# Output stage of a graph attention layer: tiles in sets of four, x loaded in the stage before, bias added by GpSimd

### What does this kernel compute?

```python
h = jnp.maximum(_layernorm(x, axis=-1), 0.0)            # x: 6250 nodes x 128
ni, nj = h[src], h[dst]                                   # 100000 edges
hidden = ni @ ni_w.T + ni_b + (nj @ nj_w.T + nj_b) + (edge_attr @ e_w.T + e_b)
hidden = jnp.where(hidden >= 0, hidden, 0.2 * hidden).reshape(E, 8, 16)
attn_logits = jnp.einsum('ehd,hd->eh', hidden, attn_proj)
ex = jnp.exp(attn_logits - segment_max(attn_logits, src)[src])
denom = segment_sum(ex, src)
messages = concat([nj, edge_attr], -1) @ msg_w.T + msg_b
agg = segment_sum(messages.reshape(E, 8, 16) * (ex / denom[src])[..., None], src)
out = x + agg.reshape(6250, 128) @ out_w.T + out_b
```

### Which lines change?

The load of x moves from the start of `output` to the start of `sums`, into a buffer that is free there, ahead of the message loads on SyncE's queue, and its padding is cleared by VectorE at that point. In `output` every step takes a set of four tiles (the last set has two) with one semaphore increment for each, from two buffers that hold a set. The bias is added to x by GpSimd, and TensorE's one-row matmul is gone. The reciprocals are written to a bank of PSUM and read from there. Each set is stored by itself. The loops are unrolled in the program.

```diff
--- before.py
+++ after.py
@@ -167,6 +167,7 @@
         t.meet()
         maxima(nc, pl, t)
         t.meet()
+        t.xs = t.node_a
         sums(nc, pl, t)
         t.meet()
         output(nc, pl, t)
@@ -1406,6 +1407,8 @@
             sems, ("msg_loaded", "one_s_ready", "exp_ready", "wm_ready", "tile_summed"))
         added = sem("added")
         lane_ready = sem("lane_ready")
+        x_loaded = sem("x_again")
+        x_cleared = sem("x_cleared")
         BANKS = 4
         lane_ps = t.psum[:, BANKS, 0:P]
 
@@ -1415,6 +1418,12 @@
             @block.sync
             def _(sp):
                 rows_of = OfUnits(nc, sp, "row_s", t.unit_row, pl.E)
+                xv = t.xs[:, :].rearrange("p (t f) -> p t f", f=D)
+                sp.dma_start(xv[:, 0:pl.WHOLE_N, :], t.x[0:pl.WHOLE_N * P, :].rearrange(
+                    "(t p) f -> p t f", p=P)).then_inc(x_loaded, 16)
+                sp.wait_ge(x_cleared, 1)
+                sp.dma_start(xv[0:pl.REST_N, pl.WHOLE_N, :],
+                             t.x[pl.WHOLE_N * P:pl.N, :]).then_inc(x_loaded, 16)
 
                 def load(i, u):
                     starts = rows_of.of_group(i, u)
@@ -1422,6 +1431,7 @@
                     load_units(t, sp, starts, range(0, Q, 2), u, msg, H2, D, loaded)
 
                 staggered(sp, N_IT, [(0, load)], W)
+                sp.wait_ge(x_loaded, 32)
 
             @block.scalar
             def _(act):
@@ -1476,6 +1486,7 @@
             def _(dve):
                 v = nc.vector
 
+                v.memset(t.xs[:, pl.WHOLE_N * D:pl.NT * D], 0.0).then_inc(x_cleared, 1)
                 dve.wait_ge(lane_ready, 1)
                 v.memset(t.nodes_flat[:, :], 0.0).then_inc(added, Q * (BANKS - 1))
 
@@ -1501,8 +1512,8 @@
 
 def output(nc, pl, t):
     D, H, HD, WM, NT = pl.D, pl.H, pl.HD, pl.WM, pl.NT
-    V = pl.V
-    N_IT = NT // V
+    SETS = [(first, min(J, NT - first)) for first in range(0, NT, J)]
+    B = 2
     with ExitStack() as ctx:
         def sb(name, shape, dt=F32):
             return ctx.enter_context(nc.sbuf_tensor(name, shape, dt))
@@ -1510,105 +1521,107 @@
         def sem(name):
             return t.semaphore(name)
 
-        def sems(name):
-            return [sem(f"{name}{u}") for u in range(V)]
-
-        inv = sb("inv", [P, NT, H])
-        xs = sb("xs", [P, NT * D])
-        mean = sb("mean", [P, U, D])
-        mean_t = sb("mean_t", [P, U, D])
-        x_loaded = sem("x_again")
-        x_cleared = sem("x_cleared")
+        mean = sb("mean", [P, B, J * D])
+        mean_t = sb("mean_t", [P, B, J * D])
+        weight = sb("weight", [P, NT * H])
         order = sem("out_order")
-        mean_ready, mean_turned, mean_t_ready, projected, out_ready = map(
-            sems, ("mean_ready", "mean_turned", "mean_t_ready", "out_projected", "out_ready"))
-        stored = sem("out_stored")
-        turn_ps = [t.psum[:, u % U, 0:D] for u in range(V)]
-        proj_ps = [t.psum[:, 2 + u % U, 0:D] for u in range(V)]
-        xv = xs[:, :].rearrange("p (t f) -> p t f", f=D)
+        mean_ready, mean_turned, mean_t_ready, projected, biased, out_ready, stored = map(
+            sem, ("mean_ready", "mean_turned", "mean_t_ready", "out_projected", "x_biased",
+                  "out_ready", "out_stored"))
+        turn_ps = [t.psum[:, k, :] for k in range(B)]
+        proj_ps = [t.psum[:, B + k, :] for k in range(B)]
+        inv_ps = t.psum[:, 2 * B, 0:NT * H]
+        xv = t.xs[:, :].rearrange("p (t f) -> p t f", f=D)
+        nodes = t.nodes_flat[:, :].rearrange("p (t f) -> p t f", f=WM)
 
         with nc.Block() as block:
             @block.sync
             def _(sp):
-                sp.dma_start(xv[:, 0:pl.WHOLE_N, :], t.x[0:pl.WHOLE_N * P, :].rearrange(
-                    "(t p) f -> p t f", p=P)).then_inc(x_loaded, 16)
-                sp.wait_ge(x_cleared, 1)
-                sp.dma_start(xv[0:pl.REST_N, pl.WHOLE_N, :],
-                             t.x[pl.WHOLE_N * P:pl.N, :]).then_inc(x_loaded, 16)
-
-                def store(i):
-                    for u in range(V):
-                        sp.wait_ge(out_ready[u], i + 1)
-                    sp.dma_start(t.out[ds(i * (V * P), V * P), :].rearrange("(t p) f -> p t f", p=P),
-                                 xs[:, ds(i * (V * D), V * D)].rearrange("p (t f) -> p t f", f=D)
-                                 ).then_inc(stored, 16)
-
-                rounds = pl.WHOLE_N // V
-                repeat(sp, rounds, store)
-                for u in range(V):
-                    sp.wait_ge(out_ready[u], N_IT)
-                last_stores = 0
-                if pl.WHOLE_N > rounds * V:
-                    sp.dma_start(t.out[rounds * V * P:pl.WHOLE_N * P, :].rearrange(
-                        "(t p) f -> p t f", p=P), xv[:, rounds * V:pl.WHOLE_N, :]).then_inc(stored, 16)
-                    last_stores += 1
-                if pl.REST_N:
-                    sp.dma_start(t.out[pl.WHOLE_N * P:pl.N, :],
-                                 xv[0:pl.REST_N, pl.WHOLE_N, :]).then_inc(stored, 16)
-                    last_stores += 1
-                sp.wait_ge(stored, 16 * (rounds + last_stores))
+                stores = 0
+                for k, (first, n) in enumerate(SETS):
+                    sp.wait_ge(out_ready, k + 1)
+                    whole = min(n, pl.WHOLE_N - first)
+                    if whole > 0:
+                        sp.dma_start(t.out[first * P:(first + whole) * P, :].rearrange(
+                            "(t p) f -> p t f", p=P), xv[:, first:first + whole, :]).then_inc(stored, 16)
+                        stores += 1
+                    if first <= pl.WHOLE_N < first + n and pl.REST_N:
+                        sp.dma_start(t.out[pl.WHOLE_N * P:pl.N, :],
+                                     xv[0:pl.REST_N, pl.WHOLE_N, :]).then_inc(stored, 16)
+                        stores += 1
+                sp.wait_ge(stored, 16 * stores)
+
+            @block.gpsimd
+            def _(pool):
+                for first, n in SETS:
+                    nc.gpsimd.tensor_tensor(xv[:, first:first + n, :], xv[:, first:first + n, :],
+                                            under(t.out_bias[:, :], n), ALU.add).then_inc(biased, 1)
 
             @block.tensor
             def _(pe):
-                def turn(i, u):
-                    pe.wait_ge(mean_ready[u], i + 1)
-                    wait_back(pe, mean_t_ready, i, u, U)
-                    nc.tensor.transpose(turn_ps[u], mean[:, u % U, :], t.ident[:, :]).then_inc(mean_turned[u], 1)
-
-                def project(i, u):
-
-                    wait_back(pe, out_ready, i, u, U)
-                    nc.tensor.matmul(proj_ps[u], t.ones[0:1, :], t.out_bias[0:1, :],
-                                     start=True, stop=False)
-                    pe.wait_ge(mean_t_ready[u], i + 1)
-                    nc.tensor.matmul(proj_ps[u], mean_t[:, u % U, :], t.w_out[:, :],
-                                     start=False, stop=True).then_inc(projected[u], 1)
-
-                staggered(pe, N_IT, [(0, turn), (1, project)], V)
+                def turn(k, n):
+                    pe.wait_ge(mean_ready, k + 1)
+                    if k >= B:
+                        pe.wait_ge(mean_t_ready, k - B + 1)
+                    for j in range(n):
+                        last = nc.tensor.transpose(turn_ps[k % B][:, j * P:(j + 1) * P],
+                                                   mean[:, k % B, j * D:(j + 1) * D], t.ident[:, :])
+                    last.then_inc(mean_turned, 1)
+
+                def project(k, n):
+                    pe.wait_ge(mean_t_ready, k + 1)
+                    if k >= B:
+                        pe.wait_ge(out_ready, k - B + 1)
+                    for j in range(n):
+                        last = nc.tensor.matmul(proj_ps[k % B][:, j * D:(j + 1) * D],
+                                                mean_t[:, k % B, j * P:(j + 1) * P], t.w_out[:, :],
+                                                start=True, stop=True)
+                    last.then_inc(projected, 1)
+
+                for k, (first, n) in enumerate(SETS):
+                    turn(k, n)
+                    if k:
+                        project(k - 1, SETS[k - 1][1])
+                project(len(SETS) - 1, SETS[-1][1])
 
             @block.scalar
             def _(act):
-                def copy_turned(i, u):
-                    act.wait_ge(mean_turned[u], i + 1)
-                    wait_back(act, projected, i, u, U)
-                    nc.scalar.copy(mean_t[:, u % U, :], turn_ps[u]).then_inc(mean_t_ready[u], 1)
-
-                staggered(act, N_IT, [(0, copy_turned)], V)
+                for k, (first, n) in enumerate(SETS):
+                    act.wait_ge(mean_turned, k + 1)
+                    if k >= B:
+                        act.wait_ge(projected, k - B + 1)
+                    nc.scalar.copy(mean_t[:, k % B, 0:n * P], turn_ps[k % B][:, 0:n * P]).then_inc(mean_t_ready, 1)
 
```

(46 more changed lines are left out.)

### Where does the old version spend its time?

The page is one execution under the profiler, slowest core; times in us unless marked ns, Lnnn a source line. Parts: engine busy times, 40 slices in busy tenths (PEclk is TensorE's granted clock), DMA queues, the critical chain, the costliest instruction groups (busy, mean ns, idle before and its releaser), DMA issues. The chain is left out here.

```text
span 2182.5 us, 56169 instructions
## 1 busy us (share of the span) xinstructions
PE 1765.9 (81%) x15339; PEld 1432.2 (66%) x15340; DVE 1297.7 (59%) x3298; ACT 906.2 (42%) x1589; POOL 1381.2 (63%) x1698
## 2 busy tenths in 40 slices
PE   0553988888888888888888399999999948888878
PEld 0222766666666666666666299999999837777755
DVE  3984655555555555555555145555555678888832
ACT  0100434343434343433434178888888712222211
POOL 0000777777777777777777567777777737777700
PEclk9986999999999999999999799999999969999955
DMA  3111555555555555555555255555555347777721
GB/s 93 67 53 39 187 179 177 182 179 181 177 183 175 183 176 182 178 183 176 181 178 180 89 140 124 125 126 125 125 124 125 88 121 195 193 195 194 180 71 47
DMA packets 358180, 320.56 MB, mean 147 GB/s; under 512 B 35946, under 2 KB 304556, under 8 KB 358146
## 3 DMA queue, kind: packets, MB, share of 16 engines
q1 hardware_dynamic: 258290, 184.34, 31.7%
q0 software_dynamic: 37632, 105.65, 13.2%
q10 hardware_dynamic: 62224, 30.16, 5.5%
HBM read 204.39 MB, written 116.00 MB: 147 GB/s over the span
## 5 line engine op out<-in xcount | busy, mean ns | idle before, releaser
L824 POOL DMA_INDIRECT sorted_rows<-rows,place x784 | 784.0, 1000 | 248.7 <-issue 185.6
L929 PE MATMUL psum<-w_edge,feat_t 128*128 128x256 f32 x1568 | 478.5, 387 | 0.0
L874 ACT COPY rows<-psum 128x1024 f32<-128x1024 f32 x196 | 198.5, 1013 | 571.1 <-DMA sorted_rows<-rows,place 357.6
L935 PE MATMUL psum<-windows,dst_hot_t 128*128 128x256 bf16 x2352 | 395.8, 276 | 0.0
L1109 PE MATMUL psum<-half,ident 128*128 128x128 f32 x1792 | 392.6, 301 | 0.0
L1154 POOL TENSOR_TENSOR hid<-hid,attn 128x512 f32<-128x512 f32 x224 | 285.2, 1273 | 132.3 <-DVE hid L1174 132.3
L935 PEld LDWEIGHTS psum<-windows,dst_hot_t 128*128 128x128 bf16 x2352 | 227.4, 97 | 128.4 <-issue 1.1
L1467 PE MATMUL psum<-wm,one_s 128*128 128x136 f32 x1792 | 267.5, 293 | 46.5 <-DVE one_s L1484 41.6
L1452 POOL TENSOR_TENSOR wm<-msg,wm 128x512 f32<-128x512 f32 x224 | 235.9, 1058 | 93.4 <-ACT wm L1430 89.9
L1174 DVE SCALAR_TENSOR_TENSOR hid<-psum,hid 128x512 f32<-128x512 f32 x224 | 155.0, 692 | 235.3 <-ACT hid L1134 235.3
L1467 PEld LDWEIGHTS psum<-wm,one_s 128*128 128x128 f32 x1792 | 224.2, 191 | 89.7 <-issue 74.2
(11 more groups left out here) (167 smaller groups left out, 2753.6 us busy)
## 6 DMA issues: line engine op xcount, KB each, us to landing
half<-sorted_rows SPq DMA_DIRECT2D x448, 132.0 KB, 2.6
feat<-in_edge_attr SPq DMA_DIRECT2D x195, 256.0 KB
msg<-sorted_rows ACTq DMA_DIRECT2D x224, 128.0 KB, 3.4
msg<-sorted_rows SPq DMA_DIRECT2D x224, 128.0 KB, 3.4
windows<-dst_table SPq DMA_DIRECT2D x196, 128.0 KB, 2.1
sorted_rows<-rows,place POOLq DMA_INDIRECT x784
dst_table<-bm_out SPq DMA_DIRECT2D x50, 128.0 KB, 1.7
out<-xs SPq DMA_DIRECT2D x4, 640.0 KB
```

The lines of the kernel that those rows point to most:

```text
L824: nc.gpsimd.indirect_dma_start(out=t.rows[:, :], out_offset=bass.IndirectOffsetOnAxis(ap=place[:, u, j:j + 1], axis=0), in_=rows[:, u, j * ...
L874: nc.scalar.copy(rows_view(u), prod_view(u)).then_inc(rows_ready[u], 1)
L929: last = nc.tensor.matmul(to, feat_t[:, u % 2, j * P:(j + 1) * P], t.w_edge[:, :], start=True, stop=not near)
L935: last = nc.tensor.matmul(to, dst_hot_t[:, u % 2, j * P:(j + 1) * P], part, start=False, stop=k == 2)
```

### How fast was the old version?

| | |
|---|---|
| time, median of 3 (lowest to highest) | 2187.97 us (2185.05 to 2188.51) |
| profiled execution, its own time | 2184.51 us |
| its span | 2182.5 us |
| TensorE busy / loading weights | 1765.9 us (81%) / 1432.2 us (66%) |
| VectorE busy | 1297.7 us (59%) |
| GpSimd busy | 1381.2 us (63%) |
| ScalarE busy | 906.2 us (42%) |
| mean granted TensorE clock | 0.947 |
| first message load of `sums` issued | 1769.3 us from the start of the span |
| transfer of x in `output` issued | 2081.05 us from the start of the span |
| last addition to x in `output` begins | 2176.28 us from the start of the span |

### Did it help?

The kernel now needs 2.7% less time.

The changed kernel takes 2128.77 us (median of 4, 2127.79 to 2130.48) beside 2187.76 us for the kernel before in the same runs: ratio 0.9733, 95% interval 0.9717 to 0.9750, so 59 us or 2.7% less. The profiled execution has a span of 2125.9 us, against 2182.5 us, and a mean granted clock of 0.965, against 0.947.

What follows compares the result with a forecast made beforehand. TensorE was taken to bound the output stage. From 2188 us, 66 us of gain and 12 us of delay gave 2134 us at the full clock, 2148 at half; it predicted 2137 us, range 2123 to 2154.

Steps and rivals of the forecast that it cites:

- TensorE bounds the output stage, at half clock: Output stage, kernel before: TensorE busy without a gap from 2130 to 2176 us at clock 0.50, 1.65 us a tile.
- Weight loads will run ahead, as no wait stands between the four matmuls of a set: Output stage: weight loads run ahead of matmuls within a set, 0.23 us a record at clock 0.50 instead of 0.36.
- The denser work will bring the clock up: Output stage: denser work resembles the sums, whose clock rose, so it rises from 0.50 here too; chance two in three.
- The set was put at 1.8 us at the full clock: Output stage, TensorE: a set of four tiles takes 1.8 us if the clock rises, the stage about 26 us.
- the 1.2 us for eight records of projections: Output stage, TensorE: eight records take about 1.2 us at the risen clock, a figure taken from the sums.
- the 2134 us of the full clock: Whole kernel if the clock rises in the output stage: 2188 - 66 + 12 = 2134 us.
- the 2148 of half: Whole kernel if the output stage stays at clock 0.50: 2148 us, with that stage ending about 51 us earlier.
- At the half clock a set was put at 2.1 us of projections and 1.1 of transpositions: Output stage at clock 0.50: these costs for a set, some 40 us of TensorE for the stage.
- The early load of x costs about 12 us in the sums: Start of the sums: x stands ahead of the messages on one queue, some 12 us of delay, hardly made up later.
- The way to end slower was that the sums stay at 0.50 after the longer stall (2275 us): Sums: 224 groups at the low clock add about 130 us, giving 2275 us; chance of ending slower 0.02.
- GpSimd's additions stay ahead and cost nothing: Output stage: GpSimd's additions, near 1.06 us for each 128x512, stay ahead.
- The last store, a further 1 us: End of the output stage: the smaller last store gives a further 1 us.

### Why was the prediction right, and where its reason was wrong?

The main cause of the 59 us is that the one-row bias matmuls left TensorE. Put back alone, with everything else of the change kept, they made the kernel take 2189.2 us. So the sets of four and the early load of x brought nothing that shows while those matmuls stayed. Conversely, in the kernel before, a bias matmul with 128 rows in place of the one-row matmul brought 2143.64 us instead of 2183.89 with no other change. What counts is that one-row and full matmuls took turns: at the granted clock of 0.50 a tile took 1.65 us with them and 1.07 us with full rows, and only without the turns did the clock rise to 1.00.

- **TensorE bounds the output stage, at half clock.** Right. The chain of waits ran through it at 1.65 us a tile. In the changed kernel it runs at 0.37 us a tile, and a set of four takes 1.46 us.
- **Weight loads will run ahead, as no wait stands between the four matmuls of a set.** This step failed. With the bias matmuls in sets of four and no wait between them each matmul still took 0.72 us at the clock of 0.50. Without them the loads ran ahead: eight records of projections took 1.90 us. A one-row matmul beside a full one was the obstacle, not the semaphore. The changed kernel with sets of one tile took 2135.89 us, so the sets add about 7 us of gain, and part of that is GpSimd's, whose additions of single tiles (0.46 us each) set the pace there until 2115 us. The forecast of the faster loads held all the same, as the change took away the one-row matmuls and the waits together; that is luck.
- The Trainium skill, TensorE: Matmul & The Clock Gate, section "The mechanism", says in its list of what overlaps that a weight load overlaps running matmuls only when the row group differs; ahead of that list it also has the load pulled ahead when it goes to the background weight buffer. The traces differ from the first and fit the second as far as full rows go: loads of 128 rows followed 128-row matmuls with no idle time ahead of them. The loads that stood idle, for 0.22 us each, were those where one row and 128 rows alternated.
- **The denser work will bring the clock up.** The outcome was right: 1.00 from 2110 to 2120 us in the changed kernel, where it had been 0.50 for 80 us. The likeness drawn to the sums was right too, but what made the work dense was the end of the alternation. The clock also rose with sets of one tile, with x loaded late (0.90 over 16 us, after a wait of 10.5 us), with one one-row matmul of 512 columns for each set, and in the kernel before with full rows for the bias. It stayed at 0.50 only where one-row and full matmuls took turns.
- **How the gain divides.** A set with alternating bias matmuls took 6.64 us at 0.50 (eight matmuls of 0.72 and 0.85 for the transpositions). The changed kernel's early sets took about 2.75 us at 0.50 (1.90 and 0.85), its later ones 1.46 at 1.00. By these, worked out in this order, three quarters of what a set saves are the matmuls and their exposed loads (3.9 us), and one quarter the clock (1.3 us). No run had alternating matmuls at 1.00, so the other order cannot be worked out.
- **The set was put at 1.8 us at the full clock.** It measured 1.46. The term that was too large is the 1.2 us for eight records of projections, which took 0.89. The row of the sums that it came from has 0.99 us of weight loads and, ahead of them, 0.25 us of idle time that VectorE ended; here no such wait stood ahead of the projections. Over twelve and a half sets the difference is 4.3 us, about half of the 8 us by which the predicted time of 2137 us was too high; another 3 us is that 2137 leaned from the 2134 us of the full clock towards the 2148 of half.
- **At the half clock a set was put at 2.1 us of projections and 1.1 of transpositions.** The forecast's own 0.23 us a record gives 1.8 and 0.9, and the changed kernel's first sets took 1.90 and 0.85. So the 2148 us of the half clock was some 5 us too high.
- **The early load of x costs about 12 us in the sums.** Right: 11.8 us. SyncE's first message load was issued 10.8 us after ScalarE's, behind x, and GpSimd's idle time ahead of the sums ended after 42.1 us with a message, where it had ended after 28.9 us with the exponentials. That the queue's order is the cause, not the bytes, is shown by x loaded in 24 parts among the messages: 2116.58 us, with the sums about as long as before (312.5 us against 311.9). What the prediction did not draw from this is that the early load as a whole brought nothing clear of noise: x loaded late in the changed kernel took 2124.54 us (ratio 0.9700 to 0.9732 to the kernel before, against 0.9717 to 0.9750 with the early load).
- **The way to end slower was that the sums stay at 0.50 after the longer stall (2275 us).** By its own figures the addition is 121 us (224 groups by 0.54), not 130. It did not happen: the clock was at 0.50 while TensorE stood idle until 1790 us, 0.76 on average over the next 10 us and 1.00 from there.
- **GpSimd's additions stay ahead and cost nothing.** Nearly. They took a median of 1.26 us, not 1.06, and never ended a wait in the changed kernel, but VectorE's first pass of the stage, which began beside the first of them, took 1.46 us where it had taken 0.30 (below).
- **The last store, a further 1 us.** Right: from the last matmul to the end it took 5.3 us instead of 6.3.

What stays open is why the alternation holds the clock at 0.50. Exposed weight loads as such do not: with one one-row matmul of 512 columns for each set the load behind it stood idle for 1.50 us at 0.50, and the clock rose. A pair of records took 0.72 us in the alternation and 0.43 us with full rows, and the runs do not tell whether this lost time holds the clock or the one-row matmuls between full ones do.

### What carries over to other kernels?

A bias matmul with one row is not small work on TensorE: between full float32 matmuls of 128 columns it cost its own time, exposed the weight loads of its neighbours, and held the clock at half. Give it full rows (an identity by the bias repeated in every row; 2143.64 us with nothing else changed), run it once for a whole bank (2138.08 us in the changed kernel), or add the bias on an engine that has time (2128.77 us). And a large transfer moved "into" an earlier stage still has a place in a queue: ahead of the first loads it cost 11.8 us, in parts among them nothing that the runs show.

### What did the runs show of the hardware?

VectorE's pass over 128x400 elements in SBUF with one tensor operand took 0.30 us in the kernel before, with GpSimd idle, and again in the changed kernel with x loaded late, where GpSimd was still waiting (0.37 us with the bias on TensorE, GpSimd idle too). It took 1.46 us where it began 0.03 us after a GpSimd addition of 128x512, and 0.65 us where those additions covered one tile (0.46 us each). The changed kernel, the one with x late and the kernel before, in the timeline:

```profile
2095.79 15.58 POOL L1557 TENSOR_TENSOR node_a<-node_a,out_bias 128x512 f32<-128x512 f32 x13 [6.24 <-POOLq L85]
2095.82 1.46 DVE L1599 TENSOR_SCALAR weight<-nodes 128x400 f32<-128x400 f32 x1 [1.22 <-PEq L85]
```
```profile
2084.28 0.30 DVE L1598 TENSOR_SCALAR weight<-nodes 128x400 f32<-128x400 f32 x1
```
```profile
2081.31 0.30 DVE L1594 TENSOR_SCALAR inv<-nodes 128x400 f32<-128x400 f32 x1
```

It looks as if the pass waited for the running GpSimd instruction to end; that was seen and not tested by itself. VectorE's passes of 0.68 us with one operand in PSUM, beside the same additions, were not slower than after GpSimd had ended. The Trainium skill, GPSIMD Engine Reference, section "8. Key points", says that GpSimd shares its SBUF interfaces with VectorE, with contention in a 2-port mode or with two SBUF inputs. The first pass agrees in that it was 1.16 us longer; these traces do not show in which mode it ran.
